# Second attention of a transformer kernel: head totals a step later, values last, POOL's normalisation against VectorE's next PSUM phase, running maxima in PSUM

**Profiler page.** One profiled execution on the slowest core, in us unless ns is written; L12 is line 12 of the kernel. 1 busy time (PEld: TensorE's weight loads), 2 busy tenths in 40 slices (PEclk: granted clock), 3 DMA queues, 4 the chain that ended last, 5 costly groups with the idle time before them and its releaser, 6 DMA issues.

```text
span 1071.4 us, 23400 instructions
## 1 busy us (share of the span) xinstructions
PE 894.6 (83%) x7015; PEld 613.6 (57%) x7016; DVE 806.5 (75%) x1751; ACT 505.1 (47%) x1401; POOL 451.0 (42%) x408
## 2 busy tenths in 40 slices
PE   3999999996956999999995577887978888657776
PEld 2677777774633666666663355655655556435554
DVE  4799999997566576454544579888888787789996
ACT  3777777774326444444442233333333323155553
POOL 2221121120002632323222778878877634455564
PEclk9999999999785999999998689999999999979997
DMA  3000000070200111111111100000000000000000
GB/s 126 10 12 10 7 10 10 7 280 2 79 1 13 38 42 43 40 43 39 44 37 44 45 25 19 23 15 22 20 17 18 5 5 1 1 1 20 20 18 22
DMA packets 36513, 33.03 MB, mean 31 GB/s; under 512 B 6557, under 2 KB 33181, under 8 KB 36213
## 3 DMA queue, kind: packets, MB, share of 16 engines
q1 hardware_dynamic: 32117, 23.57, 6.8%
q0 software_dynamic: 4352, 8.92, 3.0%
HBM read 23.56 MB, written 8.91 MB: 30 GB/s over the span
## 4 chain that ended last, share of the span: by engine, by line
PE 60%; DVE 28%; issue 6%; ACT 2%; POOL 1%; DMA 1%; DVEq 1%; ACTq 0%; POOLq 0%
PE ps_tr L889 12%; DVE head_max L1407 6%; PE ps_out L904 6%; PE ps_tr L764 6%; PE ps_tr L974 5%; PE ps_nat L775 4%; PE ps_nat L999 4%; PE ps_tr L958 3%; PE ps_out L785 3%; PE ps_nat L897 3%; PE ps_tr L768 3%; DVE shift_hi L1415 3%; DVE blk_scale L1484 2%; DVE probs L1496 2%; DVE probs L1474 1%
## 5 line engine op out<-in xcount | busy, mean ns | idle before, releaser
L560 ACT ACTIVATE probs<-ps_tr,neg_max 128x128 f32<-128x128 f32 x512 | 139.8, 389 | 57.3 <-DVE neg_max L1142 43.3
L442 POOL DMA_INDIRECT xg<-tok_z,slot_tok x72 | 70.4, 977 | 211.7 <-PE ps_in L880 134.4
L889 PE MATMUL ps_tr<-gate_up,xgT 128*128 x288 | 137.6, 601 | 2.1 <-ACT xgT L612 2.1
L481 POOL TENSOR_TENSOR gate_up<-gate_up,head_sum 128x1280 f32<-128x1280 f32 x32 | 94.3, 2946 | 81.2 <-DVE head_sum L1403 81.1
L414 POOL TENSOR_TENSOR slotted<-kT,slot_mask 128x512 f32<-128x512 f32 x32 | 33.3, 1042 | 194.5 <-ACT kT L547 194.5
L1318 DVE COPY y_tile<-ps_out 128x128 f32<-128x128 f32 x72 | 21.0, 292 | 102.1 <-PE ps_out L904 102.1
L1142 DVE TENSOR_REDUCE neg_max<-ps_tr 128x4 f32<-128x512 f32 x128 | 82.1, 682 | 18.2 <-PE ps_tr L768 18.0
L1407 DVE TENSOR_REDUCE head_max<-ps_tr 128x64 f32<-128x1024 f32 x64 | 75.0, 1213 | 26.4 <-PE ps_tr L958 26.3
L673 ACT ACTIVATE gate_up<-ps_tr 128x1024 f32<-128x1024 f32 x64 | 62.9, 1022 | 64.7 <-PE ps_tr L974 64.7
L612 ACT ACTIVATE xgT<-ps_in,beta,gamma 128x128 f32<-128x128 f32 x72 | 33.0, 458 | 126.8 <-PE ps_in L880 126.8
L974 PE MATMUL ps_tr<-shift_hi,identb 128*128 128x512 bf16 x128 | 42.9, 420 | 51.7 <-DVE shift_lo L1417 51.7
(11 more groups left out here) (220 smaller groups left out, 2031.0 us busy)
## 6 DMA issues: line engine op xcount, KB each, us to landing
sorted_y<-y_tile SPq DMA_DIRECT2D x72, 64.0 KB, 1.5
ctxT<-ctxT_dram SPq DMA_DIRECT2D x64, 64.0 KB, 1.8
gate_up<-gate_up_dram SPq DMA_DIRECT2D x1, 4096.0 KB
x_res<-x_dram SPq DMA_DIRECT2D x4, 512.0 KB, 5.7
down<-down_dram SPq DMA_DIRECT2D x1, 2048.0 KB
tok_z<-zn SPq DMA_DIRECT2D x8, 256.0 KB, 2.7
out_dram<-down SPq DMA_DIRECT2D x32, 64.0 KB, 1.6
xg<-tok_z,slot_tok POOLq DMA_INDIRECT x72, 2.5
```

What stands on the lines that cost most here:

```text
L481: pool.tensor_tensor(part, part, head_sum[:, u % 2:u % 2 + 1, BY_VECTOR:].broadcast_to([P, H, P - BY_VECTOR]), ALU.mult).then_inc(s1_norm_ ...
L560: ins = act.activation(probs_nat[:, s, j, :], ps_tr[:, s, j * P:(j + 1) * P], ACT.Exp, bias=neg_max[:, u % 2, 4 * s + j:4 * s + j + 1])
L889: pe.matmul(ps_tr[:, 2 * (u % 2) + half, :], xgT[:, u, :], gate_up[:, bass.ds(e, 1), half * F:(half + 1) * F].rearrange("p a f -> p (a f)" ...
```

**Old kernel.**

- Time, median of 3 runs: 1076.73 us (1073.28 to 1077.22)
- The profiled execution: 1073.15 us, span 1071.4 us, mean granted clock 0.939
- First and last maxima of the second attention start: 602.7 and 916.1 us
- PE busy over the whole span: 894.6 us (83%)
- DVE busy: 806.5 us (75%)
- POOL busy: 451.0 us (42%)
- POOL's normalisation (L481): 32 times, mean 2946 ns
- POOL's normalisations, step with gathers: start at 806.00 and at 815.17 us
- Maxima over heads (L1407): 64 times, mean 1213 ns
- Newton steps in the attention's loop (L1379, L1381, L1383): mean 162 ns each

**Task.**

```python
# x: 32 batches x 128 tokens x 128 features
x = x + L0_xattn(layernorm(x), ctx, masked)        # first attention
x = x + L0_moe(layernorm(x))                       # 8 experts, top 2, F=512, and a shared expert
x = x + L1_xattn(layernorm(x), ctx)                # second attention (16 heads of 8)
x = x + L1_ffn(layernorm(x))                       # FP4 quantised, 352 wide

def _L1_xattn_ref(qi, ki, vi, mask, Wq, Wk, Wv, Wo):
    q = split_heads(qi @ Wq.T); k = split_heads(ki @ Wk.T); v = split_heads(vi @ Wv.T)
    scores = einsum('bhqd,bhkd->bhqk', q, k) / sqrt(8)
    attn = softmax(scores, axis=1)                 # over the 16 HEADS, at each (query, key)
    out = merge_heads(einsum('bhqk,bhkd->bhqd', attn, v))
    return out @ Wo.T
```

**Modification.** In a step PE now makes the sums of batch i-4 (before: i-3) between the projection and the shift, and the values last, behind the shift and the output projection (of batch i-6 instead of i-5). The pair sums get a second buffer. VectorE inverts the totals and normalises its 48 columns late in the step, one batch later than before; POOL's normalisation waits for VectorE's (before: for the inverse) and so stands at the start of the next step. The maxima are written to PSUM and read from there by the split. The statistics ring holds eight batches, and Newton's chain runs per group of eight. The gathers and the residual additions of the first steps are dealt out in another way, and VectorE's part is fully unrolled instead of a loop of four steps.

```diff
+NEWTON_ROWS = 2 * RING
+STATS_AHEAD = 2 * RING
+def residual_batches(i):
+    if i == 0:
+        return [LEAD]
+    return [b for b in ([2 * i + 4, 2 * i + 5] if i < 5 else [i + STATS_AHEAD + 1]) if b < B]
+def gather_batches(i):
+    first = {0: [5, 6, 7], 1: [8, 9], 2: [10, 11], 3: [12, 13], 4: [14, 15], 5: [16, 17]}
+    return first[i] if i in first else [b for b in [i + 12] if b < B]
...
-        pair_sum = ...[:, 2048:3072].rearrange("p (h q) -> p h q", q=P)
+        pair_sum = ...[:, 2048:4096].rearrange("p (r h q) -> p r h q", r=2, q=P)
...
@@ GpSimd
             def normalise_heads(b, u):
-                pool.wait_ge(s1_recip, b + 1)
+                pool.wait_ge(s1_norm_v, b + 1)
...
-                if 4 <= i <= B + 3:
-                    normalise_heads(i - 4, u)
+                if 5 <= i <= B + 4:
+                    normalise_heads(i - 5, (u - 5) % RING)
                 if 1 <= i <= B:
                     spread1(i - 1, (u - 1) % RING)
-                if i < RING:
-                    gather(LEAD + 2 * i)
-                    gather(LEAD + 2 * i + 1)
-                if i + LEAD < B:
-                    add_experts(i + LEAD)
-                if RING <= i and i + LEAD + RING < B:
-                    gather(LEAD + RING + i)
+                for b in gather_batches(i):
+                    gather(b)
+                for b in residual_batches(i):
+                    add_experts(b)
@@ ScalarE: copy_oT (batch i-6) now first; weigh_experts ahead of the copies in the loop
@@ TensorE, order in a step behind the scores and project1
+                if sums_now:
+                    sums1(i - 4, u)
-                if values_now:
-                    values1_ready(i - 5)
-                    values1(i - 5, (u - 5) % RING, range(H))
                 if scores_now:
                     shift1(i - 2, (u - 2) % RING, 0)
                     shift1(i - 2, (u - 2) % RING, 1)
-                if sums_now:
-                    sums1(i - 3, (u - 3) % RING)
-                if values_now:
-                    output1(i - 5, (u - 5) % RING)
+                if not known(i) or 6 <= i <= B + 5:
+                    output1(i - 6, (u - 6) % RING)
+                if values_now:
+                    values1_ready(i - 5)
+                    values1(i - 5, (u - 5) % RING, range(H))
@@ VectorE
-        head_max = sb("head_max", [P, 2, HALF])
+            head_max = ps_nat[:, 1, P:2 * P].rearrange("p (a q) -> p a q", a=2)
...
             def half_sums(b, u):
                 dve.wait_ge(s1_exp, 2 * b + 2)
-                wait_past(dve, s1_sum, b)
+                wait_past(dve, s1_sum, b - 1)
...
             def step_c(i, u):
                 max_heads, max_heads, split_max      # of batch i-2
                 half_sums                            # of batch i-3
-                normalise_heads(i - 4, u)
-                normalise1(i, u)
-                add_output1(i - 6, (u - 6) % RING)
-                residual_stats(i + RING, u); each 4th step rstd_steps(...)
-                invert_sums(i - 3, (u - 3) % RING)
+                normalise1(i, u)
+                residual_stats(b) of the batches POOL finished a step ago
+                rstd_steps(b) at the end of a group of eight
+                invert_sums(i - 4, u)
+                normalise_heads(i - 4, u)
+                add_output1(i - 6, (u - 6) % RING)
-            pipelined(dve, step_c, B, 7, LEAD)
+            for i in range(B + 7):
+                step_c(i, i % RING)
```

More of the change, by code:

```diff
@@ L121, in xattn_ffn_kernel @@
         stats = sb("stats", [P, B, 6])
-        stats_ring = sb("stats_ring", [P, RING, 6])
+        stats_ring = sb("stats_ring", [P, NEWTON_ROWS, 6])
         mean_var = sb("mean_var", [P, B, 2])
@@ L143, in xattn_ffn_kernel @@
         weights1 = gate_up[:, :, :].rearrange("p e f -> p (e f)").rearrange("p (r h q) -> p r h q", r=RING, h=H)
-        pair_sum = down[:, :, :, :].rearrange("p e c d -> p (e c d)")[:, 2048:3072].rearrange("p (h q) -> p h q", q=P)
+        pair_sum = down[:, :, :, :].rearrange("p e c d -> p (e c d)")[:, 2048:4096].rearrange("p (r h q) -> p r h q", r=2, q=P)
         recip = sb("recip", [P, 2, H])
@@ L484, in step_c @@
             def step_c(i, u):
-                if 4 <= i <= B + 3:
-                    normalise_heads(i - 4, u)
+                if 5 <= i <= B + 4:
+                    normalise_heads(i - 5, (u - 5) % RING)
                 if 1 <= i <= B:
                     spread1(i - 1, (u - 1) % RING)
-                if i < RING:
-                    gather(LEAD + 2 * i)
-                    gather(LEAD + 2 * i + 1)
-                if i + LEAD < B:
-                    add_experts(i + LEAD)
-                if RING <= i and i + LEAD + RING < B:
-                    gather(LEAD + RING + i)
-            for i in range(B + 4):
+                for b in gather_batches(i):
+                    gather(b)
+                for b in residual_batches(i):
+                    add_experts(b)
+            for i in range(B + 5):
                 step_c(i, i % RING)
@@ L682, in step_c @@
             def step_c(i, u):
+                if not known(i) or 6 <= i <= B + 5:
+                    copy_oT(i - 6, (u - 6) % RING)
+                if not known(i):
+                    weigh_experts(i + STATS_AHEAD + 1, (u + STATS_AHEAD + 1) % RING)
                 if not known(i) or 1 <= i <= B:
@@ L685, in step_c @@
                     project1(i - 1, (u - 1) % RING)
[L686 to L689, removed]
+                if known(i):
+                    for b in residual_batches(i):
+                        weigh_experts(b, b % RING)
                 for half in range(2):
@@ L692, in step_c @@
                         exponent1(i - 2, (u - 2) % RING, half)
-            pipelined(act, step_c, B, 7, LEAD)
+            pipelined(act, step_c, B, 7, STATS_AHEAD + 1)
             act.wait_ge(f_rows, 1)
@@ L998, in sums1 @@
                 for n in range(8):
-                    mm = pe.matmul(ps_nat[:, 0, 0:P], ident[:], pair_sum[:, n, :],
+                    mm = pe.matmul(ps_nat[:, 0, 0:P], ident[:], pair_sum[:, u % 2, n, :],
                                    start=(n == 0), stop=(n == 7), skip_group_check=True)
@@ L1008, in step_c @@
             def step_c(i, u):
-                scores_now, sums_now = not known(i) or 2 <= i <= B + 1, not known(i) or 3 <= i <= B + 2
+                scores_now, sums_now = not known(i) or 2 <= i <= B + 1, not known(i) or 4 <= i <= B + 3
                 values_now = not known(i) or 5 <= i <= B + 4
@@ L1020, in step_c @@
                     project1(i - 1, (u - 1) % RING)
+                if sums_now:
+                    sums1(i - 4, u)
+                if scores_now:
+                    shift1(i - 2, (u - 2) % RING, 0)
+                    shift1(i - 2, (u - 2) % RING, 1)
+                if not known(i) or 6 <= i <= B + 5:
+                    output1(i - 6, (u - 6) % RING)
                 if values_now:
@@ L1023, in step_c @@
                     values1(i - 5, (u - 5) % RING, range(H))
-                if scores_now:
-                    shift1(i - 2, (u - 2) % RING, 0)
-                    shift1(i - 2, (u - 2) % RING, 1)
-                if sums_now:
-                    sums1(i - 3, (u - 3) % RING)
-                if values_now:
-                    output1(i - 5, (u - 5) % RING)
             pipelined(pe, step_c, B, 7)
@@ L1344, in first_residual, with residual_stats @@
                                              ALU.mult, ALU.add).then_inc(s1_first, 1)
-            def residual_stats(b, u):
+            def residual_stats(b):
                 if known(b) and b < LEAD:
@@ L1350, in residual_stats, with rstd_steps @@
                     dve.wait_ge(s1_resid, 2 * (b - LEAD) + 2)
-                wait_past(dve, s1_xn, b - RING + 1)
-                dve.bn_stats(stats_ring[:, u, :],
+                wait_past(dve, s1_xn, b - NEWTON_ROWS + 1)
+                dve.bn_stats(stats_ring[:, b % NEWTON_ROWS, :],
                              x_res[:, bass.ds(b, 1), :].rearrange("p a d -> p (a d)")).then_inc(s1_stats, 1)
-            def rstd_steps(base, now, seen):
+            group_end = {FIRST - 1: (0, FIRST), RING - 1: (FIRST, RING), 2 * RING - 1: (RING, 2 * RING)}
+            for first in range(NEWTON_ROWS, B, NEWTON_ROWS):
+                group_end[first + NEWTON_ROWS - 1] = (first, first + NEWTON_ROWS)
+            newton_done = {b: NEWTON_SEM * (n + 1) for n, (first, end) in enumerate(group_end.values()) for b in range(first, end)}
+            def rstd_steps(last):
+                first, seen = group_end[last]
+                base = newton_done[last] - NEWTON_SEM
+                now = slice(first % NEWTON_ROWS, last % NEWTON_ROWS + 1)
                 mean, off, v, r = mean_var[:, now, 0], nt[:, now], veps[:, now], rstd[:, now]
@@ L1386, in normalise1 @@
             def normalise1(b, u):
[L1387 to L1390, removed]
+                dve.wait_ge(s1_newton, newton_done[b])
```

(38 more changed lines are left out.)

**Predicted.** The prediction took one batch's loop through two engines, 9.12 us a step, as the bound, with TensorE nearly full after the change; 19 + 10 - 2 = 27 us gave 1050 us, between 1036 and 1066.

**After the run.** Change in run time: +4.7%.

The changed kernel takes 1127.3 us (median of 4 runs, 1123.01 to 1129.81) against 1076.97 us before: a ratio of 1.047, 95% interval 1.045 to 1.050. It is 50 us slower, where about 27 us less was forecast. The profiled execution has a span of 1121.2 us and a mean granted clock of 0.886 (before 1071.4 us and 0.939).

What follows compares the result with a forecast made beforehand.

Steps and rivals of the forecast that it cites:

- The totals leave the loop, the values come into it, worth 0.85 us: In the scores-to-scores loop through two engines: totals (1.95 us) leave, values (1.08 us) enter, worth about 0.85 us.
- the gap that the forecast had ruled out: On TensorE in a step: scores, projection, totals, shift, output and values fill it without a gap for about 8.3 us.
- TensorE is full for about 8.3 us, a step takes 8.4 to 8.6 us: Matmuls fill TensorE, VectorE comes close: a step takes 0.6 us less, about 19 us over 32 steps.
- The cast waits on SBUF access, 0.3 us from PSUM: The cast of the maxima takes 0.86 us, mostly waiting on SBUF access; read from PSUM, about 0.3 us.
- Newton's chain costs 4.4 us a time, three fewer, 10 us kept, and 2 us lost at the start and end: VectorE's Newton chain runs four times instead of seven, some 12 us, 10 kept; POOL's start and drain lose 2 us.
- the 27 us of the sum: Whole kernel's forecast gain: 19 us from shorter steps plus 10 from Newton minus 2 lost, giving 1050 us.
- The danger is POOL, whose later normalisation holds back the values, 1083 us: Rival: POOL's normalisation, starting after VectorE's, delays values; steps take 9.5 us, about 1083 us; slower by over 0.5%: chance 0.06.

**Why the prediction was wrong.**

**The main cause.** The kernel became 50 us slower because ScalarE's copy of v stands ahead of the exponentials and must wait for the values. The ring v1 has four slots: the copy for batch i-1 may only be made when the values of batch i-5 have been multiplied. With the values early in TensorE's step this copy waited about 0.5 us, and that before the exponentials could start anyway. With the values last, shift, values, copy of v, exponential and the next scores run one after the other (in six steps two weighings as well); the copy waited 157.7 us for the values in all, against 15.8 before. With that one copy moved behind the exponentials and all else of the change kept, the kernel took 1044.5 us instead of 1127.3, which is 31 us faster than before. The same move in the kernel before gave 1076.3 against 1076.4 us, so it is the clash with the new order that it undoes. With the values last as the only change the kernel before went to 1220.7 us, and with the copy moved as well to 1127.8 us.

**About half of it goes with the clock.** The wait leaves TensorE idle for 1.3 to 2.0 us ahead of the scores, nearly once a step, and in the changed kernel the clock then falls from 2.4 to 1.2 GHz for part of most steps (the granted clock was 0.80 in the attention, 0.96 before); the 16 matmuls of the totals took up to 3.6 us instead of 1.95. The Trainium skill, TensorE: Matmul & The Clock Gate, Part 1 (The HAM clock gate), says that the array's clock knows these two levels and follows how busy TensorE has been. The run with filled idle time agrees: with six unused matmuls a step in it the granted clock rose from 0.80 to 0.94 and the kernel took 1086.3 us, the wait on the copy still being there. Of the 83 us between 1127.3 and 1044.5, 41 go with the clock and the remaining 42 with the series and whatever the fillers cost. Which steps fall to the lower clock stays open: after 721 us the changed kernel ran through the totals of two steps in a row at full clock (1.79 us each by its chain), with the same idle time of 1.4 us between them.

**Step by step.**

- "The totals leave the loop, the values come into it, worth 0.85 us": true for TensorE alone. The step that failed is that the values were priced as their 1.08 us of matmuls. What waits for them was not followed: through the ring of v1 they brought the copy of v (0.27 us) and an exponential into the loop, and in six steps the weighings (0.6 us). At full clock a step of the changed kernel was 9.43 us instead of the 8.4 to 8.6 forecast, 1.4 us of it the gap that the forecast had ruled out; most others took 11 to 13 us. That the clock could fall was not priced at all.
- "TensorE is full for about 8.3 us, a step takes 8.4 to 8.6 us": near only on average, and only once the copy is out of the way. Late steps, with TensorE full, were then 7.96 us. Steps with gathers were 9.06 us: VectorE was full in them (38.9 of 40 us), because its pair sums took 2.47 us beside POOL's normalisation instead of 1.22. Newton's steps included, the average was 8.65 us (the pair sums' starts at 617.96 and 886.12 us, 31 steps apart) against 9.77 before (614.89 and 917.87).
- "The cast waits on SBUF access, 0.3 us from PSUM": right. It took 0.29 us from PSUM and 0.81 us from SBUF in otherwise equal kernels. The Trainium skill, GPSIMD Engine Reference, Specifications, says that POOL shares its SBUF interfaces with VectorE and contends there with VectorE's instructions in a 2-port performance mode or with two SBUF inputs; the two times agree with it, though no trace here shows the mode of the cast. But the wait passed on to the pair sums (1.90 us with the maxima in PSUM, 1.23 with them in SBUF). Steps with gathers were 0.6 us longer with the maxima in PSUM, late steps 0.35 us shorter, and the net gain was 6 us.
- "Newton's chain costs 4.4 us a time, three fewer, 10 us kept, and 2 us lost at the start and end": not isolated by a run. Not all of the 4.4 us is the chain: about half stands in the step behind it (827.04 to 838.44 us before, 11.40 us instead of 9.17), where the shift took 3.23 us instead of 1.90 at a granted clock of 0.83. With the copy moved, the profiled kernel gained 35.4 us between its first and last maxima (606.3 to 884.3 us, before 602.7 to 916.1) and lost 3.6 us ahead of them and 3.7 us behind them, 28.1 us less in all. Forecast were 29 gained and 2 lost, so even there the 27 us of the sum came near partly because errors offset each other.
- "The danger is POOL, whose later normalisation holds back the values, 1083 us" (its own terms, 12 less 10 and 2 more, give about 1081): not what happened. With that normalisation kept and only the copy of v moved, the kernel took 1044.5 us, and in the changed kernel POOL waits 73.1 us for ScalarE's queries. The danger was ScalarE, busy 30% of the time in this stage, which the prediction did not look at.

**What to carry to other kernels.**

When work is moved within an engine's step, follow every semaphore that it signals, ring slots set free included, and see what stands behind the waiter in its in-order queue: an engine that is busy 30% of the time, as ScalarE was here between 640 and 880 us, can put its whole queue on the critical path with one early copy. Put waits on a ring slot behind the work that others wait for. And price a new idle gap of TensorE by the clock as well as by its length: here 41 of 83 us went with the clock.

**What the runs showed of the hardware that was not expected.**

With TensorE idle for 1.3 to 2.0 us ahead of the scores in 28 steps, the granted clock was 0.80 between 640 and 880 us, against 0.96 before; 1.6 us of matmuls on constants a step, put into that gap, brought it to 0.94 and took 41 us off.

POOL's 2.89 us normalisation seems to hold VectorE's addition of two SBUF operands off until it has ended: started at 705.16 us in the kernel with the copy of v moved, the addition took 2.47 us and ended 1.08 us after POOL did (706.55 us), where it takes 1.22 us undisturbed. The Trainium skill, SBUF — State Buffer, section SBUF: two separate sides, says that whichever starts first has the shared ports for its whole instruction and the other blocks; the trace agrees, POOL having started at 703.66 us. VectorE's maxima from PSUM, 1.21 to 1.23 us each in all 64, were not slowed beside the same normalisation.
